# Four-layer graph network on one core: node features normalised in the first stage, counts stored without reciprocal, zeroing moved into neighbouring stages

### What is the reference?

```python
edge_index = jnp.stack([src, dst])
h = jnp.maximum(_layernorm(x, axis=-1), 0.0)
x = x + _L0_gnn_ref(h, src, dst, edge_weight, ...)        # GCN: segment_sum over src of h @ kernel, weighted
h = jnp.maximum(_layernorm(x, axis=-1), 0.0)
x = x + _L1_gnn_ref(h, edge_weight1, edge_index, ...)     # hyperbolic: an MLP on each edge gates h[dst], summed by src
h = jnp.maximum(_layernorm(x, axis=-1), 0.0)
x = x + _L2_gnn_ref(h, edge_index, ...)                   # three graph attention layers, 8 heads, softmax over dst
h = jnp.maximum(_layernorm(x, axis=-1), 0.0)
x = x + _L3_gnn_ref(h, edge_index, edge_type_65, ...)     # two relational convolutions
```

```python
agg = jax.ops.segment_sum(msg, seg, num_segments=n * r).reshape(n, r, d)      # seg = dst * r + edge_type
cnt = jax.ops.segment_sum(jnp.ones((msg.shape[0],), x.dtype), seg, num_segments=n * r).reshape(n, r, 1)
mean = agg / jnp.maximum(cnt, 1.0)
```

### What was edited?

`begin` is gone. x is loaded on ACT's queue from the very start, stored from ACT's queue as soon as it is there, and normalised on DVE and ACT in `prep`, in front of DVE's chain over the rows; the result stays in `x_all`, which `gcn_in` reads. The arrays for the squares and differences borrow `g.edges` and `g.sort`. The 48 clears are dealt out anew: 8 in `prep`, 5 in `tiles`, 9 in `gcn_in`, 26 in `hist`. In `order` ACT zeroes half of `counts` and its first steps wait for two of DVE's three clearings only. `columns_to_nodes` gives every other copy to ACT; it is used in four places. The counts are stored as they are, from a block without any wait, on SP's queue; `gcn_end` waits for the store. `rel0` takes the maximum and the reciprocal of the picked numbers itself, two DVE instructions of 128 x 8 for each of 208 chunks. The sums of `hyp` and of the three attention loops are zeroed on POOL inside the projection ahead of them (`zeroed`); those of the attention are allocated outside for that. In `hyp` ACT waits for the weights in a step of its own, behind the first addresses.

```diff
--- before.py
+++ after.py
@@ prepare @@
+        x_out = ph.sem("x_out")
+        x, stat = g.x_all, g.less
+        h, sq = (t[:, :, :].rearrange("p f t -> p (f t)")[:, 0:NT * D].rearrange("p (t d) -> p t d", d=D)
+                 for t in (g.edges, g.sort))
...
-                sp.wait_ge(padded, 7)
-                full, rest = N // P, N % P
-                sp.dma_start(g.x_all[:, 0:full, :], g.x[0:full * P, :].rearrange("(t p) d -> p t d", p=P)).then_inc(x_in, 16)
-                sp.dma_start(g.x_all[0:rest, full, :], g.x[full * P:N, :]).then_inc(x_in, 16)
                 sp.wait_ge(stored, 1)
...
+            @block.scalar
+            def _(act):
+                full, rest = N // P, N % P
+                act.dma_start(x[:, 0:full, :], g.x[0:full * P, :].rearrange("(t p) d -> p t d", p=P)).then_inc(x_in, 16)
+                act.wait_ge(padded, 6)
+                act.dma_start(x[0:rest, full, :], g.x[full * P:N, :]).then_inc(x_in, 16)
+                nc.scalar.preload_act_table_set("natural_log_exp_and_others")
+                act.wait_ge(x_in, 32)
+                act.dma_start(g.xs[:, :, :], x[:, :, :]).then_inc(x_out, 16)
+                layernorm_act(nc, act, g, h, sq, stat, asked, given)
...
+                dve.wait_ge(x_in, 32)
+                lanes = [Lane(dve, s) for s in lane_s]
+                layernorm_relu(nc, dve, g, lanes, x, h, sq, stat, asked, given, out=x, stored=x_out)
                 chain = Chain(dve, step)
                 dve.wait_ge(rows_in, 7 * 16)
@@ tile_order @@
+                clear_buckets(nc, g, pool, 8, 13)
@@ layernorm_relu @@
+        if stored is not None:
+            dve.wait_ge(stored, 16)
@@ begin @@
-def begin(nc, g):
-    with Phase(nc, "begin") as ph:
...
-                clear_buckets(nc, g, pool, 8, 18)
...
-                sp.dma_start(g.xs[:, :, :], x[:, :, :]).then_inc(stored, 16)
-                sp.wait_ge(stored, 16)
...
-                layernorm_relu(nc, dve, g, lanes, x, h, sq, stat, asked, given)
...
-                layernorm_act(nc, act, g, h, sq, stat, asked, given)
@@ project @@
+            if clears or zeroed is not None:
+                @block.gpsimd
+                def _(pool):
+                    if zeroed is not None:
+                        nc.gpsimd.memset(zeroed, 0.0)
+                    if clears:
+                        clear_buckets(nc, g, pool, *clears)
@@ bucket_places @@
-                clear_buckets(nc, g, pool, 18, CLEARS)
+                clear_buckets(nc, g, pool, 22, CLEARS)
@@ edges_ordered @@
-                act.wait_ge(cleared, 3)
+                nc.scalar.activation(counts[:, NR // 2:NR], g.iota[0:R, 0:1].broadcast_to([R, NR // 2]), ACT.Copy, scale=0.0
+                                     ).then_inc(halved, 1)
+                act.wait_ge(cleared, 2)
...
-                v.memset(counts[:, :], 0.0).then_inc(cleared, 1)
                 v.memset(rec[:, :, :, :], 0.0).then_inc(cleared, 1)
                 v.tensor_copy(iota, g.iota[:, :]).then_inc(cleared, 1)
+                v.memset(counts[:, 0:NR // 2], 0.0).then_inc(cleared, 1)
                 dve.wait_ge(cleared, 3)
+                dve.wait_ge(halved, 1)
...
-                chain(nc.vector.tensor_scalar(g.node[:, :, 0:R], g.node[:, :, 0:R], 1.0, None, ALU.max))
-                chain(nc.vector.reciprocal(g.node[:, :, 0:R], g.node[:, :, 0:R]))
...
-                sp.wait_ge(inverted, 2)
-                sp.dma_start(nodes_view(g.inv_count, slice(0, R)), g.node[:, :, 0:R]).then_inc(kept, 16)
-                sp.wait_ge(kept, 48)
+                sp.dma_start(nodes_view(g.counted, slice(0, R)), g.node[:, :, 0:R]).then_inc(g.counts_kept, 16)
@@ after_gcn @@
+                dve.wait_ge(g.counts_kept, 16)
@@ edges_hyperbolic @@
-                act.wait_ge(w_in, 16 * loads)
-                act.wait_ge(cleared, 6)
-                nc.scalar.activation(b3[:, 1:2], b3[:, 0:1], ACT.Copy, scale=0.5).then_inc(halved, 1)
-                act.wait_ge(halved, 1)
+                def weights_ready(c, q, i):
+                    if isinstance(c, int) and c == 0:
+                        act.wait_ge(w_in, 16 * loads)
+                        act.wait_ge(cleared, 5)
+                        nc.scalar.activation(b3[:, 1:2], b3[:, 0:1], ACT.Copy, scale=0.5).then_inc(halved, 1)
+                        act.wait_ge(halved, 1)
...
-                             (keep_h, 3), (distance, 3), (last_log, 3)], BCHUNKS)
+                             (weights_ready, 3), (keep_h, 3), (distance, 3), (last_log, 3)], BCHUNKS)
...
-                v.memset(g.sums[:, :, :], 0.0).then_inc(cleared, 1)
@@ columns_to_nodes @@
-                for t in range(NT // G):
+                for t in range(0, NT // G, 2):
                     dve.wait_ge(turned, t + 1)
+                    nc.vector.tensor_copy(*node_rows(t)).then_inc(copied[0], 1)
+            @block.scalar
+            def _(act):
+                for t in range(1, NT // G, 2):
+                    act.wait_ge(turned, t + 1)
+                    nc.scalar.activation(*node_rows(t), ACT.Copy).then_inc(copied[1], 1)
@@ edges_attention @@
-                act.wait_ge(cleared, 3)
+                act.wait_ge(cleared, 2)
...
-                v.memset(sums[:, :], 0.0).then_inc(cleared, 1)
@@ edges_relational, first layer @@
+                def at_least(c, q, i):
+                    dve.wait_ge(step_a, c * 6 + 4)
+                    v.tensor_scalar(inv[:, q % 2, :], inv[:, q % 2, :], 1.0, None, ALU.max).then_inc(step_a, 1)
+
+                def invert(c, q, i):
+                    dve.wait_ge(step_a, c * 6 + 5)
+                    v.reciprocal(inv[:, q % 2, :], inv[:, q % 2, :]).then_inc(step_a, 1)
...
-                                 (choose, 2), (add(3), 0), (take, 2), (add(4), 0), (zero_ones, 3), (turned_ones, 3),
-                                 (add(5), 0), (keep, 2), (add(6), 0), (add(7), 0)])
+                                 (choose, 2), (add(3), 0), (take, 2), (add(4), 0), (zero_ones, 3), (at_least, 2),
+                                 (turned_ones, 3), (invert, 2), (add(5), 0), (keep, 2), (add(6), 0), (add(7), 0)])
@@ gnn_kernel @@
-                begin(nc, g)
-            project(nc, g, "gcn_in", w["L0_gnn_kernel"], split=g.gcn_table16, split_cols=slice(0, D))
+                project(nc, g, "gcn_in", w["L0_gnn_kernel"], split=g.gcn_table16, split_cols=slice(0, D), source=g.x_all,
+                        clears=(13, 22))
```

75 lines of the change are left out of this document (31 added, 44 removed).

### What does the profiler show before the change?

One profiled execution on the slowest core, in us unless ns is written; L12 is line 12 of the kernel. 1 busy time (PEld: TensorE's weight loads), 2 busy tenths in 40 slices (PEclk: granted clock), 3 DMA queues, 4 the chain that ended last, 5 costly groups with the idle time before them and its releaser, 6 DMA issues. The chain is left out here.

```text
span 17585.5 us, 349788 instructions
## 1 busy us (share of the span) xinstructions
PE 11994.9 (68%) x77017; PEld 8962.3 (51%) x77018; DVE 12564.2 (71%) x30598; ACT 7334.8 (42%) x19046; POOL 11497.2 (65%) x11851
## 2 busy tenths in 40 slices
PE   4433338599997577776777767777687888844444
PEld 2222215366665466665666656666455555533333
DVE  7877769777777788887888878888765555534443
ACT  1111119555555466664666646666441222200000
POOL 2777750277775477774777747777407777767777
PEclk7555555677777555555665556655696787755555
DMA  6333334333335222222222222222395556621111
GB/s 227 96 94 94 94 79 123 105 103 102 103 103 93 70 58 58 58 58 64 58 59 58 58 65 58 58 58 58 108 413 137 177 175 175 174 60 26 26 26 32
DMA packets 1327025, 1689.35 MB, mean 96 GB/s; under 512 B 834959, under 2 KB 903311, under 8 KB 1293140
## 3 DMA queue, kind: packets, MB, share of 16 engines
q1 hardware_dynamic: 900151, 882.05, 17.2%
q0 software_dynamic: 412640, 597.16, 15.5%
q10 hardware_dynamic: 14112, 208.74, 3.1%
HBM read 1072.24 MB, written 618.81 MB: 96 GB/s over the span
## 5 line engine op out<-in xcount | busy, mean ns | idle before, releaser
L2160 POOL DMA_INDIRECT gat_from_src<-gat_src_dram,gat_src_at x4992 | 4818.5, 965 | 2122.4 <-issue 1520.4
L1635 POOL DMA_INDIRECT all_node<-hyp_dst_dram,hyp_src_at x1768 | 1716.5, 971 | 1380.7 <-ACT hyp_src_at L1653 853.2
L2909 PE MATMUL rel_ps_sum<-all_node,rel_msg 128*64 128x128 f32 x6656 | 1402.9, 381 | 1535.6 <-DVEq L2868 1506.9
L2731 POOL DMA_INDIRECT rel_from_src<-typed_dram,rel_src_at x1664 | 1691.5, 1017 | 1025.6 <-ACT rel_src_at L2746 526.3
L2383 PE MATMUL gat_ps_sum<-all_node,gat_msg 128*80 128x128 f32 x9984 | 2264.8, 420 | 42.4 <-DVE gat_msg L2277 8.1
L2909 PEld LDWEIGHTS rel_ps_sum<-all_node,rel_msg 128*64 128x64 f32 x6656 | 1121.0, 197 | 2033.7 <-DVEq L2868 1341.3
L2383 PEld LDWEIGHTS gat_ps_sum<-all_node,gat_msg 128*80 128x80 f32 x9984 | 2056.7, 251 | 102.6 <-issue 42.4
L1095 POOL DMA_INDIRECT bucket_dram<-all_node,order_index x1664 | 1611.6, 969 | 531.4 <-issue 506.8
L2731 POOL DMA_INDIRECT rel_from_src<-typed_next_dram,rel_src_at x1664 | 1585.0, 953 | 558.2 <-issue 493.0
L2325 DVE TENSOR_TENSOR gat_sums<-gat_sums,gat_ps_sum 80x128 f32 x4992 | 1391.3, 279 | 381.5 <-DVE gat_sums L2325 212.6
L2287 DVE TENSOR_TENSOR_SCAN gat_ps_log<-gat_masks,gat_top,gat_ps_log 8x1024 f32<-8x1024 bf16 x624 | 1461.8, 2343 | 225.2 <-DVE gat_sums L2325 216.6
(11 more groups left out here) (536 smaller groups left out, 26887.7 us busy)
## 6 DMA issues: line engine op xcount, KB each, us to landing
typed_dram<-typed_res SPq DMA_DIRECT2D x98, 2080.0 KB
typed_next_dram<-rel_res ACTq DMA_DIRECT2D x98, 2080.0 KB
gat_relrow<-in_rows_dram SPq DMA_DIRECT2D x624, 256.0 KB
all_node<-gcn_table_dram SPq DMA_DIRECT2D x1664, 48.0 KB
gat_from_src<-gat_src_dram,gat_src_at POOLq DMA_INDIRECT x4992
bucket_dram<-by_dst_zero POOLq DMA_DIRECT2D x48, 1326.0 KB, 6.4
gsum_rec<-bucket_dram SPq DMA_DIRECT2D x221, 288.0 KB, 2.7
all_node<-lo_rows_dram SPq DMA_DIRECT2D x221, 256.0 KB
```

Of the source, the lines that this page charges most:

```text
L1635: nc.gpsimd.indirect_dma_start(from_dst[:, q, k, :], None, g.hyp_dst[:, :], bass.IndirectOffsetOnAxis(ap=src_at[:, q, k:k + 1], axis=0)).t ...
L2160: nc.gpsimd.indirect_dma_start(from_src[:, q, k, :], None, g.gat_src[:, :], bass.IndirectOffsetOnAxis(ap=src_at[:, q, k:k + 1], axis=0)).t ...
L2731: nc.gpsimd.indirect_dma_start(from_src[:, q, k, :], None, table[:, :], bass.IndirectOffsetOnAxis(ap=src_at[:, q, k:k + 1], axis=0)).then_ ...
L2909: last = nc.tensor.matmul(ps_sum[0:D, k, :], msg[:, q % 2, k, :], member[:, q, k, :], start=True, stop=True)
```

### How long did it take before?

| | us |
|---|---|
| median of 3 runs | 17611.45 |
| lowest and highest | 17606.42, 17614.69 |
| the profiled execution | 17587.28 |
| its span, first to last record | 17585.5 |
| `prep` to `hist`, span 0 to | 366.9 |
| `order`, turn and reciprocals, to `gsum` | 366.9 to 2618.9 |
| `gsum` to `hyp_in` | 2618.9 to 3331 |
| `hyp` and its end | 3331 to 5811 |
| three times attention | 5811 to 12683 |
| `typed`, `rel0`, `rel1` | 12683 to 17585 |

### Faster or slower?

Change in run time: -1.0%.

The changed kernel takes 17433.57 us (median of 4 runs, 17423.55 to 17446.90); the kernel before, in the same comparison, 17611.68. The ratio is 0.990, with a 95% interval of 0.9883 to 0.9917. The changed kernel was measured twice more beside the experiments, as ctl_after and ctl_after2, with ratios 0.991 and 0.9908, which is 164 and 162 us of gain; the gain of about 165 us stands on all three, the last 14 on the first alone.

What follows compares the result with a forecast made beforehand. No engine was taken to bound the whole; each seam had its own last wait, and POOL bound rel0. Terms summed to 123.7 us saved, from a median of 17611.45 to 17487 us, range 17440 to 17530.

Steps and rivals of the forecast that it cites:

- hidden under POOL: In rel0, 83 us more DVE work would hide under POOL; only some chunks' latency at the loop's ends, -3 us.
- `begin` goes, and its work in `prep`: Removing the stage saves 43.3 us; its DVE work ahead of prep's chain starts that at 63.5 instead of 46.4, -17.
- The clears: Clears dealt out anew: tiles loses 1 us, gcn_in loses 10, hist with four fewer gains 11.
- the rival of the crowded front: x comes at 39, the chain starts 26 us late, gcn_in loses 15, hist keeps 5: 17506 us; chance 0.18.
- `order`'s start: DVE's memset of 10.72 us is halved and ACT's half hides: +5.4 us, at least +3.
- The turning: Turning counts and sums with every other copy on ACT saves 0, with 5 us either way for all uses.
- `order` to `gsum`: The counts' store starts without waiting for the reciprocal, but gsum's loads queue behind it: +51 us.
- The rival that they pass it: gsum's loads go through beside the counts' store, so PE starts 37 us sooner: 17450 us; chance 0.10.
- `hyp`: POOL's first gather comes 18 to 21 us sooner, but the consumers gain less, so +12 us near the lower end.
- Attention: Without DVE's memset ahead of the first gather, each of three loops starts that much sooner: +32 us.
- The rival that POOL's memsets hold up DVE: DVE stands still while POOL writes, so three projections get longer by up to 10.76 us each: 17519 us; chance 0.07.
- The rival that `rel0` turns to DVE: Two added steps hold up PE in rel0; at 0.8 us more a chunk +166 us, 17654 us; chance 0.03.

Runs made afterwards that it cites:

- e1_raw: The changed kernel without the maximum and reciprocal in rel0, so it multiplies with raw counts: 17452.04 us, ratio 0.9921 to the kernel before.
- e2_two_ops: The kernel before with the same two DVE instructions added in rel0, writing to a tile nobody reads: 17561.31 us, ratio 0.9984 to the kernel before.
- e5_no_clears: The changed kernel with no clears beside gcn_in, the nine moved back to hist: 17465.28 us, 16 over ctl_after.
- e4_store_act: The changed kernel with the store of the counts issued by ACT, on another queue than gsum's loads: 17412.58 us, ratio 0.9899 to the kernel before.
- e11_weights: The changed kernel with ACT in hyp waiting for all weights before its first step, as before: 17441.76 us beside 17421.33 of ctl_after2.
- e3_lane_psum: The changed kernel with DVE's long rel0 instruction reading the lane number from PSUM as a second tensor: 17473.79 us, ratio 0.9934 to the kernel before.

### Why was the prediction wrong?

The sum came to 123.7 and the profiled execution saved 163.7. Of the 40 between them 38.7 are one term, `rel0` and what follows it. It stood at -3, "hidden under POOL", and measured +43.3 in the loop, 6.5 back between its last gather and the next stage's first (58.8 us for 52.3) and 1 later. That the other terms come out within 1.3 us together is luck: those ahead of `order`'s last write fell 10.4 us short (21.3 for 31.7), those from there to `rel0` went 11.7 over.

The step that failed is the one from "83 us more on DVE, hidden under POOL" to a loop that stays as long as it was. The cost was right: the two instructions took 193 and 185 ns where 0.2 us was worked out, and in `rel0` POOL did not wait for DVE. What the step left out is that POOL's gathers are not of fixed length: two more instructions move DVE's others against them, and the gathers' excess fell from 107 us to 61. The rows had it: 1691.5 us for 1664 gathers in `rel0` beside 1585.0 in `rel1` is 64 ns a gather, and the earlier trace rows shows only what POOL waits for between its instructions. A wait inside one has no row. I had taken the neighbourhood of `rel0`'s bound from POOL's waits alone and never asked why the same gather had two lengths. The rest of the miss in the medians, 14 us, is that I carried over the 24.2 us between profiled run and median, which for the changed kernel is 10; in the two later sets, with gains of 164 and 162 us, the whole miss is about 40. The rows of before could have shown that gathers are held up, but not when the instructions would meet them after the edit; which way `rel0` would move is known from e1_raw and e2_two_ops only.

Point by point, in the order of the sum:

- `begin` goes, and its work in `prep`: the mechanism held. x came at 33.39 for 31 forecast, the chain at 64.44 for 63.5: 18.0 us later, for 17. In the first trace the chain itself then took 4.9 us longer; in ctl_after it did not, its last instruction starting at 116.6 for 121.3, and of the later traces e5_no_clears alone has it in full; the cause is not known.
- The clears: in `tiles` 0.9 us for 1. In `gcn_in` 15.3 for 10, at the bound of 15, as the rival of the crowded front had it. In `hist` 11.2 for 11, and the next stage does start right after DVE. e5_no_clears confirms the trade: still worth 11.5 us.
- `order`'s start: 6.7 for 5.4. ACT's 6400 columns took 5.54 us, under the bound of 8.0. The loop behind it took 1.9 us longer.
- The turning: PE's 100 transposes in `order` took 15.3 us before and after, those of the three attention stages 16.7 to 17.3 before and 17.0 to 17.3 after. Nothing, as forecast.
- `order` to `gsum`: 54.1 for 51. The loads did wait behind the store, 37 us. The rival that they pass it falls; e4_store_act shows that they do on another queue, and that passing is worth about half of what it seems.
- `hyp`: 22.3 - 8.0 = 14.3 for 12. Near in size by luck, and wrong in its reason. I had put the loss down to consumers that keep pace; e11_weights shows POOL bounding the loop, and the 8 us are its gathers, 975 ns for 971 in the mean (1768 x 0.0045), for which the forecast had no term.
- Attention: 37.3 for 32, of which three memsets are 32.2. The rival that POOL's memsets hold up DVE falls: at its three seams the first gather came 13.0, 13.4 and 13.0 us earlier against the last one of the loop before, more than the memset of 10.7. Where the other 2 to 3 us at each come from is not known.
- The rival that `rel0` turns to DVE did not come true, but it was near: e3_lane_psum, with 0.47 us more a chunk on DVE, took 36 to 44 us more in the loop.

### What carries over to other kernels?

Where an engine "never waits", compare the mean length of its instructions with that of the same ones elsewhere in the trace: a difference is a wait that no row names, and here it was worth more than most seams. In a loop that POOL bounds with gathers, look for DVE's fast SBUF-to-SBUF instructions and those with two operands in SBUF: here they cost POOL from nothing to 0.7 us each (the fast one 0.34 in the mean before the change, 0.24 after), by where in a gather they start, so that a small edit beside them can move the time either way. Moving the fast one to ACT, which had room, gained 48 us. And a store that nobody waits for still held up what was behind it on its queue, for 37 us; on another queue the loads passed it, but half of the 20 us so gained went back in slower loads.
